# A macaron block with two expert layers: attention and last expert stage in one block, a table cleared later, folds and lists in pieces, the tiles' results copied by ScalarE

**Profile.** One profiled execution on the slowest core, in us unless ns is written; L12 is line 12 of the kernel. 1 busy time (PEld: TensorE's weight loads), 2 busy tenths in 40 slices (PEclk: granted clock), 3 DMA queues, 4 the chain that ended last, 5 costly groups with the idle time before them and its releaser, 6 DMA issues. The chain is left out here.

```text
span 1837.2 us, 38493 instructions
## 1 busy us (share of the span) xinstructions
PE 1402.6 (76%) x9699; PEld 1122.1 (61%) x9699; DVE 1173.4 (64%) x4664; ACT 953.8 (52%) x2785; POOL 1111.8 (61%) x1171
## 2 busy tenths in 40 slices
PE   0248848886989699999999999999237666777737
PEld 0147737776878566666667666667126655666635
DVE  3426634665566588988998898888335555545534
ACT  0036625564555577777777777777114444443410
POOL 5756723667664236676767676643617777777760
PEclk9999979999999899999999999999659999898979
DMA  9967776776877201111212121111125444444428
GB/s 377 385 188 222 225 237 198 210 223 194 219 216 212 93 24 56 56 62 56 63 57 66 59 63 59 55 41 39 65 61 161 137 137 136 136 132 136 141 93 363
DMA packets 255857, 259.58 MB, mean 141 GB/s; under 512 B 34080, under 2 KB 230816, under 8 KB 253088
## 3 DMA queue, kind: packets, MB, share of 16 engines
q1 hardware_dynamic: 212496, 166.86, 30.3%
q0 software_dynamic: 43008, 90.25, 14.8%
q10 hardware_dynamic: 144, 0.03, 0.0%
HBM read 126.45 MB, written 130.55 MB: 140 GB/s over the span
## 5 line engine op out<-in xcount | busy, mean ns | idle before, releaser
L1296 POOL DMA_INDIRECT y_rows<-ys,e_index x320 | 310.5, 970 | 128.4 <-issue 85.1
L192 POOL DMA_INDIRECT placed_group<-xr,index x256 | 247.9, 968 | 179.4 <-DVE xr L181 90.9
L192 POOL DMA_INDIRECT placed_rows<-xr,index x256 | 260.8, 1019 | 119.2 <-issue 75.6
L384 DVE SCALAR_TENSOR_TENSOR z_e_h<-bank,z_xg,z_e_silu 128x96 f32<-128x96 f32 x448 | 121.3, 312 | 210.0 <-ACT z_e_silu L376 201.9
L873 ACT ACTIVATE prob<-bank,neg_max 128x256 f32<-128x256 f32 x512 | 237.5, 473 | 33.9 <-DVE neg_max L964 32.8
L365 PE MATMUL bank<-expert_s,z_e_xT 128*128 x896 | 195.1, 342 | 11.7 <-issue 6.4
L964 DVE TENSOR_REDUCE neg_max<-bank 128x2 f32<-128x512 f32 x256 | 174.4, 682 | 26.2 <-PE bank L768 26.2
L697 POOL DMA_INDIRECT rows_of<-y_group,index_y x160 | 153.9, 962 | 46.9 <-issue 45.9
L974 DVE TENSOR_SCALAR prob<-prob,row_inv 128x256 f32<-128x256 f32 x512 | 169.2, 372 | 9.0
L778 PE MATMUL bank<-ident,prob 128*128 128x128 f32 x1024 | 163.9, 283 | 11.5 <-DVE prob L974 7.7
L881 ACT ACTIVATE probT<-bank 128x512 f32<-128x512 f32 x256 | 153.7, 600 | 34.2 <-PE bank L778 19.1
(11 more groups left out here) (238 smaller groups left out, 3234.8 us busy)
## 6 DMA issues: line engine op xcount, KB each, us to landing
z_xg<-placed_group SPq DMA_DIRECT2D x448, 96.0 KB
xg<-placed_rows SPq DMA_DIRECT2D x320, 104.0 KB
y_group<-z_ys SPq DMA_DIRECT2D x224, 128.0 KB
placed_group<-z_zeros SPq DMA_DIRECT2D x3, 6144.0 KB, 54.2
parts<-y_rows SPq DMA_DIRECT2D x16, 1024.0 KB
expert_s<-in_expert_w SPq DMA_DIRECT2D x4, 2560.0 KB, 22.6
placed_rows<-z_zeros SPq DMA_DIRECT2D x1, 6656.0 KB, 22.2
y_rows<-ys,e_index POOLq DMA_INDIRECT x320
```

The source lines that it names most:

```text
L192: self.nc.gpsimd.indirect_dma_start(out=table, out_offset=bass.IndirectOffsetOnAxis(ap=self.index[:, r, s, k:k + 1], axis=0), in_=self.xr[ ...
L1296: nc.gpsimd.indirect_dma_start(out=y_rows, out_offset=bass.IndirectOffsetOnAxis(ap=e_index[:, c // IDX_GROUP % IDX_SLOTS, c % IDX_GROUP:c ...
```

**Starting point.**

| | us |
|---|---|
| median of 3 runs | 1836.58 |
| lowest and highest | 1832.32, 1837.55 |
| the profiled execution, timed | 1838.93 |
| its span in the trace | 1837.2 |
| first stage, about | 0 to 610 |
| attention, about | 610 to 1311 |
| routing of batch 15, barrier, lists, first tiles | 1311 to 1375 |
| tiles of the last stage | 1375 to 1784 |
| parts, sums and output | 1784 to 1837 |

**Computes.**

```python
x = x + 0.5 * ffn(layernorm(x))          # 16 x 256 tokens of 128 values
x = x + attention(layernorm(x))          # 16 heads of 64
x = x + 0.5 * ffn(layernorm(x))          # the same weights

def ffn(x):                              # 64 experts, each token uses 8
    probs = softmax(x @ gate_w.T); top_w, top_i = top_k(probs, 8)
    top_w = top_w / sum(top_w)
    out = sum over the token's 8 experts e of
          top_w[e] * ((silu(x @ gate_proj[e]) * (x @ up_proj[e])) @ down_proj[e])

def attention(x):
    q, k, v = heads of x @ Wq.T, x @ Wk.T, x @ Wv.T
    return (softmax(q @ k.T * scale) @ v) @ Wo.T + bo
```

**Modification.**

1. Attention and experts are registered in one block: the barrier and the clearing of semaphores between them are gone. In its place POOL waits for the folds and for the last projection unit before `tile_order`, and SP waits for the lists and for the scatters of all 16 batches before its first load. `tile_order` stands ahead of the scatters of batch 15.
2. The clearing of `placed_rows` moves from SP's queue behind the first group to its queue at the start of attention, behind the weights; POOL waits for it before its first scatter there.
3. `take_y` moves from DVE to ACT, and one step on: ACT copies pair q-1 after its work on q+3, q+2 and q+1.
4. `slots` is cut in two; the second part, `weigh`, comes one pair later in the first stage. In attention the two stand together as before.
5. `index_y_of` and `fold_rows` become generators. The first is done in three pieces at pairs 5, 7 and 9 of ten, the second in four pieces in four successive pairs (first stage, each 12 pairs and not 13) or in the four half steps of t=0 and 1 (attention).
6. `index` waits in so many words for the scatters whose index buffer it takes.

```diff
+    def weigh(self, dve, r):          # the rest of slots, from here on
         dve.wait_ge(self.exp_done, r + 1)
...
-    def take_y(self, dve, q):
+    def take_y(self, act, q):
...
-        self.nc.vector.tensor_copy(self.ys[...], self.y_ps[q % 2][:, 0:2 * D]).then_inc(self.y_ready, 1)
+        self.nc.scalar.activation(self.ys[...], self.y_ps[q % 2][:, 0:2 * D], ACT.Copy).then_inc(self.y_ready, 1)
...
     def on_act(self, act, q, pairs):
...
+        if q - 1 in pairs:
+            self.take_y(act, q - 1)
...
# attention, SP, after the bias
+                sp.dma_start(placed_rows.rearrange("(e r) c -> r e c", r=REGION)[0:P],
+                             zeros[:, :].unsqueeze(1).broadcast_to([P, E, ROW])).then_inc(rows_cleared, 16)
# attention, POOL
+                    if b == 1:
+                        pool.wait_ge(rows_cleared, 16)
...
-                router.place(pool, BATCH - 1, placed_rows, 0, 2 * TOP_K)
# attention, DVE, in the half steps
+                        if n in FOLD_AT and t < 2:
+                            next(folding[0], None)
# first stage, SP
-                    if g == 0:
-                        clear(3, placed_rows, ROW, REGION)
# first stage, DVE
-            FOLD_EVERY = 13
+            FOLD_EVERY = 12
+                        if q - 8 in ROUTED and q - 8 in pairs:
+                            router.weigh(dve, ROUTED[q - 8])
...
-                        if o == 9 and q in pairs and j < GROUPS[g]:
-                            index_y_of(FROM[g] + j, g)
+                        if o == 5 and q in pairs and j < GROUPS[g]:
+                            finding = index_y_of(FROM[g] + j, g)
+                        if o in (5, 7, 9) and q in pairs and j < GROUPS[g]:
+                            next(finding, None)
# experts, SP
+                for n in range(XR):
+                    sp.wait_ge(router.placed[n], router.SENT * len(range(n, BATCH, XR)))
# experts, POOL
+                pool.wait_ge(all_combined, combined_all)
+                pool.wait_ge(unit_done, units_all)
                 tile_order(pool, e_ints, e_scratch, e_expert_i, e_slot_i, SLOT_TILES, known)
+                router.place(pool, BATCH - 1, placed_rows, 0, 2 * TOP_K)
# experts, DVE, index
+                    if g >= IDX_SLOTS:
+                        for q in (2 * (g - IDX_SLOTS), 2 * (g - IDX_SLOTS) + 1):
+                            dve.wait_ge(expert.sent[q % YP], 32 * (q // YP + 1))
# the blocks
-            attention(block)
-        retire_semaphores()
-        with nc.Block() as block:
-            experts(block)
+            router, unit_done, units_all, combined, combined_all = attention(block)
+            experts(block, router, unit_done, units_all, combined, combined_all)
```

More of the change, by code:

```diff
@@ L479, in macaron_block @@
         index1 = mb("index1", [P, BATCH, 2, TOP_K], I32)
+        zeros = mb("zeros", [P, ROW])
+        warm = mb("warm", [P, 1])
         xr = mb("xr", [P, XR, 2, ROW])
@@ L1031, in step @@
                         take_xn(n + 1)
-                    for j in range(len(LATER)):
-                        if (n, t) == (FOLD_AT[j], 0):
-                            fold(j)
+                    if n in FOLD_AT and t == 0:
+                        folding[0] = fold(FOLD_AT.index(n))
                     for place in (EVEN, ODD):
+                        if n in FOLD_AT and t < 2:
+                            next(folding[0], None)
                         m, h = later(n, 2 * t + place + SCALED_AHEAD)
@@ L1194, in _ @@
                 for pairs in PAIRS_OF:
-                    for q in range(pairs.start - 3, pairs.stop):
+                    for q in range(pairs.start - 3, pairs.stop + 1):
                         expert.on_act(act, q, pairs)
@@ L1262, in _, with experts @@
                             dve.wait_ge(g_in[(j - 1) % 2], 2 * TOP_K * 16 * ((j - 1) // 2 + 1))
-                            fold_rows(dve, j - 1, rows_of[:, (j - 1) % 2, :, :, :], folded, 3 * (j - 1), combined)
-        def experts(block):
+                            folding = fold_rows(dve, j - 1, rows_of[:, (j - 1) % 2, :, :, :], folded, 3 * (j - 1), combined)
+                        if g == LAST and 1 <= j <= FOLDS_BEFORE and o < 4:
+                            next(folding, None)
+        def experts(block, router, unit_done, units_all, all_combined, combined_all):
             lists = Lists(nc, sem, "el", bank[5], e_scratch, e_tables, SLOT_TILES, REGION, True)
@@ L1321, in _ @@
             def _(act):
-                nc.scalar.activation(expert.silu_s[:, 0, 0, 0:1], neg_half[:, 0:1], ACT.Silu)
-                for q in range(-3, PAIRS_HERE.stop):
+                nc.scalar.activation(warm[:, :], neg_half[:, 0:1], ACT.Silu)
+                for q in range(-3, PAIRS_HERE.stop + 1):
                     expert.on_act(act, q, PAIRS_HERE)
@@ L1358, in _ @@
                     dve.wait_ge(part_in[b], 16)
-                    fold_rows(dve, b, parts[:, b, :, :].rearrange("p (s k) d -> p s k d", s=2), folded, 3 * (b // 2), whole)
+                    for _step in fold_rows(dve, b, parts[:, b, :, :].rearrange("p (s k) d -> p s k d", s=2), folded, 3 * (b // 2), whole):
+                        pass
         with nc.Block() as block:
```

32 lines of the change are left out of this document (20 added, 12 removed).

**After the run.** New time over old: 0.9583, so faster.

The changed kernel takes **1758.68 us** (median of 4 runs, 1755.66 to 1761.77) against 1835.62 before (4 runs): ratio 0.9583, 95% interval 0.9557 to 0.9609, 76.9 us less. Five later runs gave 1756.89 and a ratio of 0.9556 (0.9541 to 0.9572). The profiled execution took 1761.77 us, span 1760.0.

What follows compares the result with a forecast made beforehand. It took PE and DVE to bound the first stage and attention, a chain between attention and the last stage, and POOL the last stage's tiles. Terms sum to -80.6 us: 1838.93 to 1758.3, 1756 for the median; range 1734 to 1783.

Steps and rivals of the forecast that it cites:

- Clear: First group switch: moving the clear away cuts first load to first turn, -17.7 us (16 to 19).
- Lists before the last copy and pieces in groups 1 and 2: First stage: earlier lists at two switches -3 us (0 to -4); slots, weights, index_y pieces, copies off DVE -21 (-6 to -30).
- The price on ACT: First stage: ACT, behind after its table changes, has 0.38 us more per pair to catch up with; 0.4 us a batch.
- The sign named for the slots: First stage: distance of ACT's copies around slots and folds below 2.2 us, undisturbed still 1.54.
- Folds and index_y in the third group: Third group of the first stage: pieces remove stalls of folds and index_y, -15 us of 17 (-5 to -18).
- rival A: First stage: another limit (POOL's scatters, DMA engines, SP's later loads) keeps a third of 39 us; 1782 us, chance 14%.
- Folds in attention: Attention, steps 0 and 1: cutting the folds doesn't lessen DVE's work, so -1 us of 14 (0 to -14).
- rival B: Attention: the fold's burst was what PE waited for, so all 14 us go; 1743 us, chance 10%.
- One block: Attention to last stage: lists start before the last scatter, first load 25.5 us earlier, 1.5 us added to scatters; -24 us.
- rival C: Batch 15's scatters block under the lists by the port lock for all 6 us; 1761 us, chance 5%.
- First result on ACT: Last stage: ACT copies pair 0 one step later than DVE did, +1.1 us to the first scatter (0.5 to 2.5).
- Rival E: Last stage: ACT waiting for a free `ys` holds copies PE needs, pairs take 4.2 us; 2017 us, chance 3%.

Runs made afterwards that it cites:

- results on DVE: The changed kernel with the copies of the tiles' results back on DVE, one pair step earlier, in both expert stages; 1767.68 us, ratio 0.9621.
- store twelve behind and four buffers: The changed kernel with STORE_BEHIND 12 in place of 9: a result is stored behind the load of the pair twelve on; 1760.56 us, ratio 0.9577.
- store twelve behind and eight buffers: The changed kernel with STORE_BEHIND 12 in place of 9 and YP 8 in place of 4 result buffers; 1753.88 us, ratio 0.9535.

**Why the prediction was right, and where it was not.**

Forecast 1756 us, range 1734 to 1783; measured 1758.7 and, again, 1756.9. The sum was -80.6 us; the spans of the two profiled executions are 77.2 and 82.1 us under that of before. But that the sum came so close is in part luck: one term fell 8.5 us short, and two others gave 7.7 us more than they were put at.

- *Clear*, -17.7: measured -18.0 at the switch (20.65 to 2.61), 17.3 when undone. The cover in attention held.
- *Lists before the last copy and pieces in groups 1 and 2*, -3 and -21: by the means -13.0 and -14.6, **-27.6** in all. The mechanism was right: without the copies' move 14.1 of it is lost (results on DVE), without the pieces of index_y 8.2. The slots and weights and the lists weren't undone alone, so their share isn't shown. The price on ACT showed as said: the two steps about its table change take 3.30 and 2.43 us, 0.5 together above those before (3.06, 2.17). An undisturbed pair stayed at 1.54. The sign named for the slots, steps of ACT's copies below 2.2 us, was met by the step with the slots and the next one in 7 of 11 batches; in the other four one of the two takes 2.3 to 2.75 us. Before, the longest was 2.5 to 3.4 in each.
- *Folds and index_y in the third group*, -15: measured **-6.5**, near the low end of its bounds (5 to 18): the term that failed. The step was to price a fold at 3.38 - 1.54 = 1.84 us and to add six of them, as if each pair around were undisturbed. Without any fold or gather the group still takes 149.2 us, so what the folds of before could give back was some 7 us, not 15. Around five of the six folds a step of ACT's copies still takes 2.2 to 3.0 us, where the prediction had named less than 2.2. Under the fold lay a second stop, by the traces SP's queue, which a fold's stall had covered: while a pair stood, SP could catch up. Before, and with whole folds, there is no wait for a store; with pieces there are 18. This is near to rival A, which named POOL, the DMA engines and SP's later loads as limits of the first stage, but not SP's own time for issuing. A was called unlikely in this group because PE rarely waited for a load there. That reading was right, but it was taken behind the stalls that the change removes. PE's waits for loads and for ACT's late copies, 5.8 us (3.8 and 2.0), make up the larger part of the missing 8.5.
- *Folds in attention*, -1: measured **-5.1**, and 4.3 to 4.6 undone. I argued that DVE is behind with its work and that cutting the work makes it no less. The work is the same, but PE's turn waits for one scaled block of it, and the burst stood ahead of that. By the distance of those adds a batch with a fold now takes 42.1 to 42.3 us; 42.6 was the sign for no gain, 41.2 that for rival B. The gain is about a third of what B named.
- *One block*, -24: **-25.2**, 23.5 to 25.2 undone. The scatters of batch 15 beside the lists: from weights to the last scatter 21.03 us (1261.27 to 1282.30) against 20.75 before, so 0.3 us and not 1.5; none took more than 1.11 us (the sign for rival C was 1.2). The prediction had read a quarter out of the earlier trace rows, 0.6 us for 2.4 us of adds, and that was a misreading. The scatter at 716.87 began 0.50 us into the first of the three adds (1.21 us), and of the 0.71 us that were left of it it lost 0.59; the other two adds cost it nothing. Timelines of DVE and POOL, an add that was there first and one that came second:

```profile
483.40 1.22 DVE L574 TENSOR_TENSOR rows_of<-rows_of 128x1024 f32<-128x1024 f32 x1
483.41 2.03 POOL L1168 DMA_INDIRECT rows_of<-y_group,index_y  x1 [0.30 <-issue]
...
440.23 0.94 POOL L1168 DMA_INDIRECT rows_of<-y_group,index_y  x1 [0.30 <-issue]
440.27 1.22 DVE L574 TENSOR_TENSOR rows_of<-rows_of 128x1024 f32<-128x1024 f32 x1
```

  A gather takes 0.95 us by itself. Over the 36 scatters and gathers that start with more than 0.1 us of such an add left (three traces), each loses what is left of the add less 0.12 to 0.13 us, from 0.01 us lost of 0.14 to 1.08 of 1.21. Where the add starts second, neither is longer than usual (35 cases). So only a scatter's start matters: five of the 16 of batch 15 start inside an instruction of the lists with 0.19 to 0.24 us left, and lose 0.06 to 0.14 us each. The Trainium skill (SBUF — State Buffer, "SBUF: two separate sides") has the port pair of VectorE and GpSimd as an exclusive lock for the whole instruction. The trace agrees where the add is first, and doesn't where the scatter or gather is.
- *First result on ACT*, +1.1: +1.3 and +1.6 (+0.5 to +1.2 in the experiments with the copies on ACT), and 11.4 us again with the results on DVE.
- *Rival E* did not come in the last stage: POOL waits for `ys` once for longer than its usual gap. Its mechanism, ACT standing in its own queue before the copy that PE needs, did come in group 3, in a mild form.

What stays open is how much of group 3's 146 to 149 us is SP's. It isn't the gathers, the pieces, the number of result buffers or the order of loads and stores, each tried; and SP has 1.4 or 1.5 us of gaps in 124 to 127 us in all of these runs but the one with the store twelve behind and four buffers (3.6). By its rows SP needs at the least three times 1.51 and once 2.09 us for four pairs, 132 us for 80; with its slow instructions its stores are 1.84 us apart on average in the changed kernel, which makes 147 us for 80, as an estimate. But no run took work off SP, so this is read from the traces and not shown by an experiment. A smaller part is the clock: in the changed kernel it stands at 0.50 (1.2 GHz) from the first turn to 421 us, and the first four steps of ACT's copies take 8.3 us; with the store twelve behind and eight buffers the clock rises earlier and they take 7.0.

**What to carry over.**

A stall that a row shows is not what its removal gives: ask which wait lies just beneath it, and whether the row that clears that wait was measured behind the very stall. To price it, leave the work out altogether and time the stage; that floor bounds every way of spreading the work. Look at the queue that issues the transfers as at an engine: a wait for a DMA can be its late issue, so time the issue and the landing apart. And a burst on a busy engine costs by what stands behind it in the queue, not by its length.

**What I had not expected of the hardware.**

Issuing a transfer costs its queue more than I had counted: SP's DMA instructions take 0.33 (load) and 0.43 us (store), and with the register operations two loads and a store come to 1.5 us, as long as a pair takes on PE.

In the run without gathers, where only loads and stores move, the movement itself stops about every 14 us. The DMA view of 480 to 484 us of it, GB/s in 40 slices of 0.1 us:

```profile
GB/s 123 184 223 162 115 310 230 284 256 279 269 274 215 159 118 67 0 0 0 23 46 115 261 338 146 31 8 15 5 15 20 20 128 138 192 269 336 323 330 307
```

Twice in 4 us the rate falls from some 270 and 340 to between 0 and 67 GB/s for 0.6 to 0.7 us. The windows at 452, 466 and 494 us look alike. At each of these places the trace has a transfer of 16 KB on the queue of kind "instruction" (at 480.59 one of 1.64 us), and one of SP's DMA instructions takes 1.1 to 1.5 us in place of 0.33 or 0.43 (at 481.54 1.06 us). A store was outstanding too: the one issued at 479.83 held the copy at 483.85. That these belong together is likely; which holds which wasn't tried.
